# Expert stage with tokens along the free axis and three rounded products per down projection

### What is the reference?

```python
xf = x.reshape(-1, Hd)
for j in range(C):
    residual = xf
    gate = (xf @ router_W[j] + router_b[j]) / TEMP
    biased = gate + gate_bias[j]
    _, ids = jax.lax.top_k(biased, TOPK)
    sel = (ids[:, :, None] == jnp.arange(E)[None, None, :]).any(axis=1)
    weights = jax.nn.softmax(jnp.where(sel, gate, -jnp.inf), axis=-1)
    h = jnp.einsum('nh,ehi->eni', xf, exp_Wup) + exp_bup[:, None, :]
    h = jax.nn.silu(jnp.einsum('eni,eij->enj', h, exp_Wg) + exp_bg[:, None, :]) * h
    eo = jnp.einsum('eni,eih->enh', h, exp_Wdown) + exp_bdown[:, None, :]
    combined = jnp.einsum('ne,enh->nh', weights, eo)
    s = (xf @ share_Wup + share_bup).reshape(-1, NS, I)
    s = jax.nn.silu(s @ share_Wg + share_bg) * s
    share_out = (s @ share_Wdown + share_bdown).sum(axis=1)
    z = combined + share_out
    y = residual + z
    y = y * jax.lax.rsqrt(jnp.mean(y * y, axis=-1, keepdims=True) + EPS) * norm_w[j]
    xf = y
```

### What was edited?

Everything in the expert stage now has features as rows and tokens along the free axis, the down products too. A down product is three f32r products of 512 columns (high by high, high by low, low by high), all experts of a chunk adding up in one PSUM bank. For that the hidden tile is rounded (ScalarE, two units behind its gate) and the rounding's remainder is taken (VectorE for experts, GpSimd for the shared pair). The two shared units are added first by GpSimd, and the pair has one down product. The routing weight now multiplies the silu's result (GpSimd), so it is needed as a row that stands on all partitions: the weights are transposed, copied, written to DRAM and read back by two DMAs that give each partition the row. The same is done with the norm's factors. The norm's sum over features is a product with ones. The transposes back, and the four weigh-and-add instructions of VectorE per expert, go. The output leaves transposed and the host turns it. TensorE runs four units ahead in up and gate, with three PSUM banks for up; the shared units of chunks 0, 1 and 2 come before the first expert. Routing is done in four groups of two chunks, before in one of four and two of two. Added lines of the diff, cut to the core (what they replace are the functions of the same names in the listing):

```diff
+        GROUPS = [range(n, n + 2) for n in range(0, NCH, 2)]
+        AHEAD = 4
+        SHARED, EXPERTS = range(2), range(2, UN)
+        UNITS_M = [(n, k) for n, ks in ((0, SHARED), (1, SHARED), (2, SHARED), (0, EXPERTS), (1, EXPERTS), (2, EXPERTS), (3, SHARED),
+                                        (3, EXPERTS), (4, SHARED), (5, SHARED), (4, EXPERTS), (5, EXPERTS), (6, SHARED),
+                                        (7, SHARED), (6, EXPERTS), (7, EXPERTS)) for k in ks]
+        LATE, LATE_AT = UNITS_M.index((2, 1)), UNITS_M.index((2, 2))
+        DOWNS = [u for at in range(ALL) for u in ((LATE, at) if at == LATE_AT else (at,))
+                 if UNITS_M[u][1] and not (at == u == LATE)]
+        SPLIT_UNITS = [u for u in range(ALL) if UNITS_M[u][1]]
+        RING = [u for u in SPLIT_UNITS if u != LATE]
+        EXPERT_UNITS = [u for u in range(ALL) if UNITS_M[u][1] >= 2]
+        SQUARES_AT = (14, 20, 26, 34, 44, 50, 60, 66)
+        ROWS_AT = (0, 1, 10, 17, 28, 31, 42, 47)
+        ROUTED_AT = (None, 7, 26, 40)
...
+        def first_logits_pe(pe):
+            pe.wait_ge(own["h"], CH + 2)
...
             def up_gate(u):
+                n, k = unit(u)
                 if n == 0:
                     pe.wait_ge(mo["split"], 1)
                 else:
                     pe.wait_ge(mo["xsplit"], n)
+                if u == 2:
+                    pe.wait_ge(mo["logit"], 1)
+                if u >= 3:
+                    pe.wait_ge(mo["hh"], u - 2)
                 if u >= 2:
...
             def down(u):
+                n, k = unit(u)
+                if k == 0:
+                    return
+                if k == 1:
+                    pe.wait_ge(mo["low_shared"], n + 1)
+                    if n >= 2:
+                        pe.wait_ge(mo["y"], n - 1)
+                    if n == 1:
+                        pe.wait_ge(mo["wT"], 1)
                 else:
+                    pe.wait_ge(mo["low"], experts_until(u))
+                d = slot(u)
+                w = 6 if k == 1 else k - 2
+                to = bank(5 + n % 2)
+                pe.matmul(to, piece(DN_HIGH, w), HI[d], start=k == 1, stop=False, skip_group_check=True)
+                pe.matmul(to, piece(DN_HIGH, w), LO[d], start=False, stop=False, skip_group_check=True)
+                pe.matmul(to, piece(DN_LOW, w), HI[d], start=False, stop=k == UN - 1, skip_group_check=True)\
+                    .then_inc(mo["dn_ps"], 1)
+            def biases(u):
+                n, k = unit(u)
+                if k == 6:
+                    pe.wait_ge(mo["wT"], n + 1)
+                    pe.matmul(bank(5 + n % 2), MW["bdn"][0:8, :], chunk(HOT, n % CH)[0:8, :], start=False, stop=False,
...
+            def transposed_weights(n, to):
+                pe.wait_ge(mo["w"], n // 2 + 1)
...
+            def squares(n):
+                pe.wait_ge(mo["sq"], n + 1)
+                for t in range(TPC):
+                    ins = pe.matmul(bank(7)[:, 2 * t:2 * t + 2], YSQ[:, t * P:(t + 1) * P], K["ones"][:, 0:2],
...
+                        ins = pe.matmul(bank(7)[:, 8 + 8 * t:8 + 8 * t + E], Y[n % 2][:, t * P:(t + 1) * P], RW1,
+                                        start=True, stop=True)
+                ins.then_inc(mo["ss_ps"], 1)
+            def spread_rstd():
...
+            pe.wait_ge(mo["fused"], 3)
+            for u in range(AHEAD):
+                up_gate(u)
+            for u in range(ALL + AHEAD):
+                if u + AHEAD < ALL:
+                    up_gate(u + AHEAD)
+                if u == 3:
+                    second_logits()
+                for n in at_step(ROWS_AT, u):
+                    if n == 2:
+                        pe.wait_ge(mo["logit"], 2)
+                    elif n > 2:
+                        pe.wait_ge(mo["ss"], sum(first < u for first in SQUARES_AT))
+                    if n < 2:
+                        pe.wait_ge(own["h"], CH + CH)
+                    transposed_weights(n, bank(6) if n == 0 else bank(7))
+                for n in at_step(SQUARES_AT, u):
+                    pe.wait_ge(mo["wT"], sum(first < u for first in ROWS_AT))
+                    if n:
+                        pe.wait_ge(mo["ss"], n)
+                    squares(n)
+                if u < ALL:
+                    biases(u)
+                    if u == LATE_AT:
+                        down(LATE)
+                    if u != LATE:
+                        down(u)
...
+            def high(u):
+                n, k = unit(u)
+                if k == 0:
+                    return
+                if k == 1:
+                    act.wait_ge(mo["pair"], n + 1)
+                else:
+                    act.wait_ge(mo["hh"], u + 1)
+                if u in RING[3:]:
+                    act.wait_ge(mo["dn_ps"], downs_until(RING[RING.index(u) - 3]))
+                act.activation(HI[slot(u)], HH[u % 3], ACT.Copy).then_inc(mo["high"], 1)
...
+            def copy_weights(n, at_bank):
+                act.wait_ge(mo["wT_ps"], n + 1)
+                if n >= CH:
+                    act.wait_ge(mo["y"], n - CH + 1)
+                    act.wait_ge(mo["sw"], E * (n - CH + 1))
+                act.activation(chunk(HOT, n % CH)[0:8, :], at_bank[0:8, :], ACT.Copy).then_inc(mo["wT"], 1)
             act.wait_ge(mo["fused"], 1)
...
+            def weighted(u):
+                n, k = unit(u)
+                e = k - 2
+                pool.wait_ge(mo["s"], u + 1)
+                pool.wait_ge((first_rows if e < 3 else last_rows)[n % 2], 16 * (n // 2 + 1))
+                pool.tensor_tensor(SB[u % 3], SB[u % 3], WB[n % 2][:, e * CT:(e + 1) * CT], ALU.mult).then_inc(mo["sw"], 1)
+            def add_shared(u):
+                n, k = unit(u)
+                pool.wait_ge(mo["hh"], u + 1)
+                pool.tensor_tensor(HH[u % 3], HH[u % 3], HH[(u - 1) % 3], ALU.add).then_inc(mo["pair"], 1)
+            def low_shared(u):
+                pool.wait_ge(mo["high"], splits_until(u))
+                pool.tensor_tensor(LO[slot(u)], HH[u % 3], HI[slot(u)].bitcast(f32), ALU.subtract).then_inc(mo["low_shared"], 1)
             for n in range(1, CH):
                 split(n)
+            for v in range(SQUARES_AT[-1] + AHEAD + 2):
+                if v < ALL:
+                    _, k = unit(v)
+                    if k >= 2:
+                        weighted(v)
+                    elif k == 1:
+                        add_shared(v)
+                if 2 <= v < ALL + 2 and unit(v - 2)[1] == 1:
+                    low_shared(v - 2)
+                for n in squared_at(v):
+                    pool.wait_ge(mo["y"], n + 1)
+                    if n:
+                        pool.wait_ge(mo["ss_ps"], n)
+                    pool.tensor_tensor(YSQ, Y[n % 2], Y[n % 2], ALU.mult).then_inc(mo["sq"], 1)
+                for n in at_step(SQUARES_AT, v, AHEAD + 1):
+                    pool.wait_ge(mo["ss"], n + 1)
+                    if n >= 2:
+                        pool.wait_ge(mo["norm"], n - 1)
+                    if 2 <= n < 6:
+                        pool.wait_ge(mo["logit"], n // 2 + 2)
+                    pool.tensor_tensor(rstd[n % 2], ss[n % 2], lnhalf, ALU.pow).then_inc(mo["rstd"], 1)
+                for n in at_step(SQUARES_AT, v, AHEAD + 7):
+                    if n < CH:
+                        split(CH + n)
...
             def hidden(u):
+                n, k = unit(u)
                 bias = MW["sbup"][:, k:k + 1] if k < 2 else MW["bup"][:, k - 2:k - 1]
                 dve.wait_ge(mo["up_ps"], u + 1)
+                if k < 2:
+                    dve.wait_ge(mo["s"], u + 1)
+                else:
+                    dve.wait_ge(mo["sw"], experts_until(u))
                 if u >= 3:
...
+            def low(u):
+                if unit(u)[1] < 2:
                     return
...
             def total(n):
...
             def norm(n):
+                dve.wait_ge(mo["y"], n + 1)
+                y, r = tiles_of(Y[n % 2]), RB[n % 2].rearrange("p (s t) -> p t s", t=TPC)
+                if n < NCH - 1:
+                    dve.wait_ge(row_in[n % 2], 16 * (n // 2 + 1))
+                else:
+                    dve.wait_ge(mo["rstd"], n + 1)
+                    for t in range(TPC):
+                        ins = dve.tensor_scalar(YSQ[:, t * P:(t + 1) * P], K["ident"], rstd[n % 2][:, t:t + 1], None, ALU.mult)
+                    ins.then_inc(mo["ss"], 1)
+                    dve.wait_ge(mo["ss_ps"], NCH + 1)
+                    r = tiles_of(bank(0))
                 if n < CH:
...
+            for v in range(SQUARES_AT[-1] + AHEAD + 1):
+                if 2 <= v < ALL + 2:
+                    low(v - 2)
+                if v < ALL:
+                    hidden(v)
+                if v < 2:
+                    choose_dve(dve, 0, v + 1)
+                if v == 3:
+                    weights_dve(dve, 0)
+                for n in totals_at(v):
+                    total(n)
+                for n in at_step(SQUARES_AT, v, AHEAD):
```

(178 more changed lines are left out.)

343 lines of the change are left out of this document (131 added, 212 removed).

### What did one profiled run look like?

One profiled execution on the slowest core, in us unless ns is written; L12 is line 12 of the kernel. 1 busy time (PEld: TensorE's weight loads), 2 busy tenths in 40 slices (PEclk: granted clock), 3 DMA queues, 4 the chain that ended last, 5 costly groups with the idle time before them and its releaser, 6 DMA issues. The chain is left out here.

```text
span 535.7 us, 9861 instructions
## 1 busy us (share of the span) xinstructions
PE 418.0 (78%) x3494; PEld 328.3 (61%) x3494; DVE 379.8 (71%) x705; ACT 239.5 (45%) x424; POOL 175.8 (33%) x149
## 2 busy tenths in 40 slices
PE   2587875999976980256897965499999999999993
PEld 0566664686744430153565753388888888887882
DVE  6868997744666667787147994067788798878875
ACT  1397871631125379834189971025222242224220
POOL 6577762088681000016026642040122112201011
PEclk9998986888998795556899996589999999999998
DMA  8300000000000111111012222100000000000000
GB/s 338 125 1 2 1 2 2 1 1 2 1 0 26 44 44 44 44 46 44 26 50 60 58 60 62 36 2 1 1 0 1 2 2 0 2 20 1 21 21 20
DMA packets 20636, 16.23 MB, mean 30 GB/s; under 512 B 2288, under 2 KB 19056, under 8 KB 20208
## 3 DMA queue, kind: packets, MB, share of 16 engines
q1 hardware_dynamic: 20592, 15.64, 9.0%
HBM read 14.58 MB, written 1.05 MB: 29 GB/s over the span
## 5 line engine op out<-in xcount | busy, mean ns | idle before, releaser
L1481 ACT ACTIVATE arena<-PS,small 128x512 f32<-128x512 f32 x64 | 44.0, 688 | 117.1 <-PE PS L1406 117.0
L1421 PE MATMUL PS<-t_moe,arena 128*128 128x128 f32 x512 | 70.0, 280 | 1.6 <-DVE arena L1589 1.5
L1421 PEld LDWEIGHTS PS<-t_moe,arena 128*128 128x128 f32 x512 | 65.4, 193 | 8.4 <-DVE arena L1589 4.5
L1589 DVE SCALAR_TENSOR_TENSOR arena<-PS,t_moe,arena 128x512 f32<-128x512 f32 x64 | 48.0, 750 | 26.1 <-issue 19.0
L1609 DVE SCALAR_TENSOR_TENSOR arena<-PS,arena 128x128 f32<-128x128 f32 x192 | 53.7, 342 | 3.8 <-PE PS L1421 3.7
L1404 PE MATMUL PS<-mod_high,powers 128*128 128x512 f32 x128 | 55.9, 437 | 0.0
L1406 PE MATMUL PS<-mod_high,powers 128*128 128x512 f32 x128 | 50.8, 397 | 0.0
L1405 PE MATMUL PS<-mod_low,powers 128*128 128x512 f32 x128 | 50.4, 394 | 0.0
L434 PE MATMUL PS<-arena 128*128 128x128 f32 x256 | 37.0, 291 | 10.5 <-POOL arena L535 10.5
L434 PEld LDWEIGHTS PS<-arena 128*128 128x128 f32 x256 | 36.0, 206 | 14.4 <-ACT arena L488 8.8
L1518 POOL TENSOR_TENSOR arena<-arena 128x512 f32<-128x512 f32 x8 | 8.3, 1042 | 110.0 <-DVE arena L1619 110.0
(11 more groups left out here) (295 smaller groups left out, 917.8 us busy)
## 6 DMA issues: line engine op xcount, KB each, us to landing
chosen<-w_subject SPq DMA_DIRECT2D x64, 64.0 KB, 1.8
chosen<-w_category SPq DMA_DIRECT2D x64, 64.0 KB, 1.8
t_moe<-moe_w SPq DMA_DIRECT2D x1, 1625.5 KB, 12.4
X<-x_fm SPq DMA_DIRECT2D x1, 1024.0 KB, 5.1
chosen<-x_tm SPq DMA_DIRECT2D x1, 1024.0 KB, 7.6
out<-arena SPq DMA_DIRECT2D x4, 256.0 KB, 2.3
t_attn<-attn SPq DMA_DIRECT2D x2, 321.5 KB, 8.3
t_ffn<-ffn_w SPq DMA_DIRECT2D x1, 576.0 KB, 9.0
```

Of the source, the lines that this page charges most:

```text
L1421: ins = pe.matmul(to[:, t * P:(t + 1) * P], HH[u % 3][:, t * P:(t + 1) * P], w, start=k >= 2 or (k == 0 and t == 0), stop=k >= 2, skip_gro ...
L1481: act.activation(SB[u % 3], bank(2 + u % 2), ACT.Silu, bias=gbias[:, k:k + 1]).then_inc(mo["s"], 1)
L1589: dve.scalar_tensor_tensor(HH[u % 3], bank(u % 2), bias, SB[u % 3], ALU.add, ALU.mult).then_inc(mo["hh"], 1)
```

### How fast was the old version?

| what | value |
|---|---|
| median of 3 runs (lowest to highest) | 535.38 us (533.32 to 541.39) |
| the profiled execution: its time, its span | 537.49 us, 535.7 us |
| TensorE busy | 418.0 us (78%) |
| VectorE busy | 379.8 us (71%) |
| ScalarE busy | 239.5 us (45%) |
| GpSimd busy | 175.8 us (33%) |

### What was predicted before the run?

TensorE was taken to bound the expert stage. From 535.4 us, 19 us less TensorE work and 8 us given back (5 at the start, 2 at the last norm, 1 in hiccups) made 524 us, range 513 to 541 us.

### Faster or slower?

New time over old: 1.0238, so slower.

The median rose from 536.11 us to 547.47 us (four runs each). The ratio is 1.0238, with a 95% interval of 1.0158 to 1.0318: slower beyond the noise, while the interval leaves open whether by more than 2%.

A forecast was written before the change was run, and what follows sets the result against it.

The forecast's parts named there:

- TensorE's work falls by 19 us: Expert stage: down products 39 us against 58 us, transposes back (some 4 us) gone, small products 11 us against 7 us.
- split of a unit's 2.28 us: Expert unit on TensorE before the change: six 512-column products take 1.37 us, the f32 down product some 0.9 us.
- 5 us of waiting at the start: Start of the expert stage: TensorE waits for first routing and weights through DRAM; 5 us left despite three chunks' shared units.
- The way of the weights through DRAM: Start of the expert stage: TensorE waits for the weights to reach all partitions, within the estimated 5 us.
- The chain fits within four units ahead: Expert unit: silu, GpSimd product of 1.04 us, 0.75 us product, rounding and remainder fit within TensorE's four-unit lead.
- 1 us of hiccups: Between chunks of the expert stage: some 1 us lost in all.
- VectorE's load to 130 us: VectorE: its load was estimated to fall to some 130 us.
- 2 us at the end: Last norm, after the expert stage: one more product and four scalings, costing 2 us.
- Nothing ahead of the stage: Before the expert stage, which began at about 351 us: the forecast sum held no term for this part.
- The other side that was named: Expert units: five-step chain over three engines misses 2.06 us, loses 0.5 us in each of 48; 548 us; slower by over 2%: 0.14.

### Why was the prediction wrong?

The change was forecast to take the kernel to 524 us, and it went to 547.5 us, slower by 2.4% (1.6 to 3.2%).

**The main cause** is that VectorE comes too late for TensorE. Every expert unit now depends on it twice: for the hidden tile (up product and bias, times the weighted silu) and for the remainder that the rounding of this tile leaves. Two things delay it. GpSimd's new product per expert unit reads SBUF, and VectorE's instructions with two operands from SBUF stand still meanwhile: the remainder took 940 ns in the mean where it takes 688 ns alone. And the routing, the choice of each token's experts, stands in VectorE's fixed order in blocks, of which one lasted 3.35 us. With GpSimd's product cut to 8 of 512 tokens the kernel took 538.7 us, with the routing of six chunks left out 539.5 us, with both 531.9 us: 15.6 us less than the changed kernel, more than the 11.4 us that the change lost. From the first up product of the stage to the end of the last down product TensorE then stood idle 8.1 us, in the changed kernel 19.5 us.

That it is GpSimd's reading which holds the remainder up was shown by two kernels in which GpSimd follows the cut product with an instruction that nobody waits for: with a full-size product the remainder took 1003 ns in the mean and the kernel 554.8 us, with a memset of 956 ns, which reads nothing, 724 ns and 536.8 us. The times of these two kernels differ by more than the reading: the product took 1325 ns, and TensorE's granted clock in the stage was 0.93 with it and 0.99 with the memset.

A third delay is GpSimd's own fixed order. In one place it held a sum, a norm's power and a chunk's rounding, 4.16 us together, ahead of a product for which VectorE waited 5.44 us; TensorE stood 1.53 us behind it, and still 1.52 us with the routing left out.

**TensorE's work falls by 19 us: about right.** With both delays out TensorE was busy 155.0 us in the stage, against 173.5 us before: 18.4 us less, of which 1.95 us are the first logits, which now stand ahead of the stage. The prediction's split of a unit's 2.28 us was a little off: in the timeline of before the four down products take 0.81 us (409.74 to 410.55 us) and not 0.9, and the six products ahead of them 1.47 us and not 1.37; the two errors cancel.

**5 us of waiting at the start: about right.** The rows of TensorE's timeline where it waits for the first routing (in brackets the idle time before) have some 5 us:

```profile
360.07 0.47 PE L1492 MATMUL PS<-mod_high,powers 128*128 128x512 f32 x1 [0.84 <-ACT arena L1585]
...
364.21 0.47 PE L1492 MATMUL PS<-mod_high,powers 128*128 128x512 f32 x1 [1.16 <-issue]
...
368.90 0.60 PE L1528 MATMUL PS<-t_const,arena 128*8 128x128 f32 x4 [3.08 <-DVE arena L1737]
```

The way of the weights through DRAM, which was to be part of this, cost nearly nothing: GpSimd waited 0.9 us for these rows in the whole stage.

**"The chain fits within four units ahead", with 1 us of hiccups: this step failed.** Behind the start TensorE stood idle 14.4 us in the stage, not 1 us. The step took the chain's instructions at their durations in the kernel before, where GpSimd hardly worked in this stage, and summed VectorE's load to 130 us, which is below TensorE's. Both hide what counted. A duration from a stage where the neighbour is idle doesn't hold where it works. And a sum says nothing of where in the order a block stands. VectorE was in fact busy 129.9 us in the stage, which is in part luck, since some 12 us of it are what the 48 remainders took longer (0.25 us each). In 21 us without routing (405 to 426 us) TensorE was busy 21.00 us, chain and all; in 24 us with it (426 to 450 us, GpSimd's block included), 19.38 us.

**2 us at the end: too small.** It was 4.2 us. The second-last chunk's norm goes ahead of the last one's, and TensorE's two products of the tail ran at its lower clock (0.59 granted in 535 to 549 us).

**Nothing ahead of the stage: missed.** The profiled execution reached the stage 5.3 us later than before. Of this, 1.95 us are the moved logits, and the rest lies within the scatter of executions at that point.

**The other side that was named**, a chain that cannot hold 2.06 us a unit and loses 0.5 us in each of 48 units, 548 us, has the right time, but the loss isn't spread like that: in the 21 us without routing the same chain held the pace, and the waits stand in a few places.

The Trainium skill, "SBUF — State Buffer", section "Who interferes with whom", states the rule: "A DVE instruction with two SBUF inputs contends with a GpSimd instruction that reads SBUF, not with one that only writes it". This case's traces agree: in the changed kernel 14 remainders that no GpSimd instruction overlapped took 688 ns, the other 34 took 1043 ns, and 17 that only memsets overlapped, in the kernel with the memsets, took 691 ns. VectorE's product for the hidden tile, which has one operand in PSUM, took 745 ns with or without GpSimd beside it.

What stays open: how the 8.8 us that the cut product gave back divide between stalls of VectorE and the chain, which is 0.95 us shorter per unit with it, as no kernel here has the full chain without the reading; how the 15.6 us divide between stretched routing and stretched remainders; what GpSimd's block costs in all; and what the order of the last two norms alone would give back. None of these was tried.

### What carries over to other kernels?

Before work is given to an idle GpSimd, look at which of VectorE's instructions in that stage read two operands from SBUF, and price them as held up until GpSimd's instruction ends. An instruction put behind another one in the same fixed order isn't taken off the chain: see what then waits for it. Where an engine's result is wanted in every unit, the longest block in its fixed order counts against the run-ahead, not its share of busy time. Try a stage with the new work of one engine shrunk to a few columns: order and waits stay, and the time tells what the work's length and its neighbours cost together.

### What did the runs show of the hardware?

- VectorE is not slowed in proportion but stops. A remainder of the changed kernel stood from 518.66 to 519.83 us; GpSimd's product ran from 518.19 to 519.28 us, so it ended 0.55 us after that. Alone it would have taken 0.69 us. Of the 24 remainders of this kernel that began during a GpSimd instruction, at least 0.1 us before its end, and outlasted it, 21 ended 0.55 us after it, however long they had stood.
- It goes both ways: in the changed kernel GpSimd's 128x512 product took 1089 ns in the 8 cases in which VectorE ran no instruction with two operands from SBUF meanwhile, and 1208 ns in the mean of the other 40.
- GpSimd's time for 128x512 also differs by its operands: the square of one tile took 1042 ns, the product of two chunks that followed the cut product 1289 ns in the 6 cases without such an instruction of VectorE.
- Holes of TensorE cost twice. In the kernel with a full-size product behind the cut one the granted clock was 0.80 in 425 to 450 us and 0.77 in 475 to 490 us, that is, after its waits TensorE spent part of both at the lower of its two levels (1.2 and 2.4 GHz). With the memset in its place it was 1.00 in both. Over the stage TensorE was busy 168.3 us with the product and 157.0 us with the memset, for the same products.
